# Degrees and first aggregation of a four-layer graph network in one stage by blocks of 512 source nodes

## The chip, the cores and the metric

The kernel runs on one core of one Trainium2 chip. The metric is the device time of one execution in microseconds, as the median of several runs. The engines are TensorE (PE; its weight loads are shown as PEld), VectorE (DVE), ScalarE (ACT), GpSimd (POOL) and SyncE (SP), which issues most DMA transfers.

## What is computed

A graph of N = 4096 nodes with 128 features passes through four layers. Each layer normalises the nodes, applies ReLU, and aggregates over the dense 4096x4096 float32 adjacency `adj` (64 MB). The change touches the first layer and what feeds the second:

```
h       = relu(layernorm(x))                       # before each layer
deg     = (adj + I).sum(axis=1)
d       = deg ** -0.5
support = h @ W0.T + b0
x       = x + d[:, None] * ((adj + I) @ (d[:, None] * support))      # layer 0
# layer 1: xw = relu(layernorm(x)) @ W1.T + b1, then mean and standard deviation of xw over all nodes,
#          then the same aggregation of (xw - mean) / std
# layer 2: graph attention; layer 3: signed attention with gated cells
```

Layer 0 needs the degree of a source before its scaled support can be multiplied. Layer 1 needs the first layer's result of all nodes before its batch norm is known.

## The kernel before

**Tiling.** P = 128, W = 512. There are T = 32 tiles of 128 nodes, and C = G = 8 groups of 512 (Q = 4 tiles). The transposed adjacency lies in DRAM as 64 units: unit (c, g) holds 512 destinations (chunk c) by 512 sources (group g), as a 128 x 2048 float32 block of 1 MB (8 KB for each partition). `ring` is an SBUF buffer of eight such slots. There are eight PSUM banks of 128 x 512 float32.

**Degree stage** (lines 329 to 336 on SP, `deg_body` on ACT, DVE and PE). SP loads the rows of `adj`, 32 tiles of 2 MB, into `ring`, four at a time. For each tile DVE sums the first half (line 780) and ACT the second (line 447); the sums go to `degp`. Beside it, chunk by chunk, DVE normalises x (`norm_in`, `norm_out`), PE turns the result (`turn`, line 1288), ACT keeps it as `hT` with ReLU (line 440), PE multiplies it by W0 with the bias as an extra product (lines 1322, 1323), and DVE keeps the support in `reg3` (line 783). When all 32 sums are there, DVE and ACT work out the degrees and the two vectors `dinv0`, `dinv1` (lines 791 to 798, root on ACT in line 455).

**First aggregation** (pass "agg0"; the second, "agg1", has the same code). SP loads the 64 units into the slots, chunk by chunk (`load`, line 350). ACT rounds a unit to the fast float32r format (`a_hi`, line 515), DVE takes the remainder (`a_lo`, line 874); the scaled support is split in the same way into `s_hi` and `s_lo` (`scale`, lines 811 to 813). PE multiplies in three terms, with the support as weights and the adjacency moving (lines 1411 to 1413), 12 matmuls of 512 columns for a unit, into two banks in turn. The identity's part is added by `own_rows`. After a chunk, ACT keeps the sum, PE turns it (`turn_sum`), DVE adds it to x (line 830) and normalises, PE turns and multiplies by W1 (`turn_h`, `project`, line 1327), ACT keeps the result in `reg3` (line 462) and DVE takes its statistics (line 838); all of that is written into the next chunk's units. The last chunk's part stands alone. Then the batch norm's mean and root (lines 847 to 851, root on ACT in line 525), and the second aggregation starts with `bn_norm`, `turn_bn` and `scale`.

**Later stages.** The attention stage ("gat", line 1445) multiplies unsplit float32 with the unit as weights, 16 products of 128 x 128 by 129 columns for a unit. The edge, norm and out passes follow; the change leaves them as they are.

**Order.** Every engine works through its own program in order and waits on semaphores; the order around the change is written out by hand. A wait of SP holds up every transfer behind it.

Of the kernel before, what the change touches and what calls it, by code (L numbers as in the profile page):

```python
# [8 lines left out]
AX = mybir.AxisListType  # L9
# [37 lines left out]

LN_STEPS = {"deg": 5, "agg0": 6, "agg1": 6, "gat": 11}
# [34 lines left out]


def over_chunks(eng, body):

    body(0, True)
    with eng.Fori(1, C) as c:
        body(c, False)


def build(nc, x_d, rows_d, cols_d, diag_d, w_d, gru_d, col_d, row_d, masks_d, lines_d, out_d):
    with ExitStack() as ctx:
# [88 lines left out]

        xw = reg3[:, :].rearrange("p (t f) -> p t f", f=P + 1)
# [63 lines left out]
        s_rows = [sem(f"row_tile_loaded{i}") for i in range(4)]  # L247
# [12 lines left out]
        s_ahi, s_alo = ({p: sem(f"{p}_unit_{what}") for p in ("agg0", "agg1")} for what in ("high", "low"))  # L260
        PASSES = ("agg0", "agg1", "gat", "edge", "norm", "out")
        s_mm = {p: sem(f"{p}_unit_multiplied") for p in PASSES}
        s_sum, s_turn = ({p: sem(f"{p}_{what}") for p in ("agg0", "agg1", "edge", "norm")}
# [33 lines left out]

        def loaded(p, c, g):

            n = c * G + g  # L300
            return s_unit[n % SLOTS[p]], arrival[p, n]
# [20 lines left out]
        def _(sp):  # L322
            sp.dma_start(x[:, :].rearrange("p (t f) -> p t f", f=P),
                         x_d.rearrange("(t p) f -> p t f", p=P)).then_inc(s_xin, 16)
            for dst, src in ((wts, w_d), (cols, col_d), (rows, row_d), (gru, gru_d), (diag, diag_d)):
# [12 lines left out]

            user = {}

            def load(p, n):

                slot = n % SLOTS[p]
                if slot in user:
                    sp.wait_ge(*unit_read(*user[slot]))
                else:
                    sp.wait_ge(s_degd, T - 3 + slot // 2)
                    sp.wait_ge(s_dega, T - 3 + slot // 2)
# [20 lines left out]
            for p in ("agg0", "agg1", "gat"):  # L369
                for n in range(C * G):  # L370
                    load(p, n)
# [57 lines left out]
        def _(act):  # L429
# [4 lines left out]
            def keep_hT(p, c, first, func):  # L434
                act.wait_ge(s_hturn[p], c + 1)
                if not first:
                    act.wait_ge(s_proj[p], c)
                elif p != "deg":
                    act.wait_ge(s_proj[NODE[NODE.index(p) - 1]], C)
                act.activation(hT[:, :], bank[3][:, :], func).then_inc(s_hT[p], 1)  # L440

            def deg_body(c, first):
                for s in range(4):
                    act.wait_ge(s_rows[s], c * 16 + 16)
                    if s or not first:
                        act.wait_ge(s_dega, c * 4 + s)
                    act.activation(work[:, 0:N // 2], ring[:, s * N + N // 2:(s + 1) * N], ACT.Copy,  # L447
                                   accum_out=degp[:, at(c, 2 * Q, 2 * s + 1, 1)]).then_inc(s_dega, 1)
                    if s == 0:
                        root("deg", c)  # L450
                    if s == 2:
                        keep_hT("deg", c, first, ACT.Relu)
            over_chunks(act, deg_body)
            act.wait_ge(s_degs, 3)
            act.activation(deg[:, 3 * T:5 * T], deg[:, T:3 * T], ACT.Sqrt).then_inc(s_degr, 1)


# [21 lines left out]
            for p in ("agg0", "agg1"):  # L479
# [7 lines left out]
                def keep_sum(p, c):  # L487
# [4 lines left out]
                    elif p == "agg1":  # L492
                        act.wait_ge(s_bnturn, C)
# [1167 lines left out]
```

## Time and profile before

| | us |
|---|---|
| median of 3 runs (2152.71 to 2156.17) | 2153.16 |
| profiled execution | 2154.86 |
| its span, first to last instruction | 2153.1 |
| PE busy in it | 1910.1 |
| DVE busy | 1652.7 |
| ACT busy | 1248.5 |

The profiled execution is the one from which all rows below come. Engine busy times are totals over stages with different limits; the stages have to be looked at one by one, with the windows view (busy time of each engine, granted clock of TensorE as a share of its full 2.4 GHz, busy share and rate of the DMA engines). Matmuls are pipelined: a record lasts longer than the distance to the next. Each unsplit float32 product is two records.

### The profile page before, as it was taken

To read this page: it belongs to the slowest core of one execution; us is meant where nothing else is said; L and a number is where in the kernel's file an instruction comes from. 1 tells how busy PE (TensorE), PEld (TensorE's weight loads), DVE (VectorE), ACT (ScalarE), POOL (GpSimd) and SP (SyncE) were. 2 spreads that over 40 slices of the span, in tenths; PEclk is the share of its full clock that TensorE was granted. 3 is DMA by queue.
4 is the path that set the end of the run, shared out by engine and by line. 5 is a ranking of instruction groups with operands and counts; after the bars stand their busy time and mean duration, and the time that the engine had idled before them with its cause. 6 is when DMAs were issued, how large, how long until landed. Compare 5 with 4: busy or idle time off the path is not lost.

```text
span 2153.1 us, 21391 instructions
## 1 busy us (share of the span) xinstructions
PE 1910.1 (89%) x7805; PEld 1162.6 (54%) x7805; DVE 1652.7 (77%) x2442; ACT 1248.5 (58%) x1393; POOL 0.8 (0%) x7
## 2 busy tenths in 40 slices
PE   2336999699988889899999959899999999999997
PEld 1224888478878888844444436544444444444443
DVE  4668999698868989976656553498898888988985
ACT  3445666356669898810000010298878788887873
POOL 0000000000000000000000000000000000000000
PEclk9999999899999999999999979999999999999998
DMA  9999999488866767678998658632342323323220
GB/s 389 429 429 360 338 337 340 178 296 320 321 254 233 254 220 251 226 282 299 322 331 299 238 228 295 206 113 98 118 141 84 126 99 112 111 104 127 101 75 11
DMA packets 81561, 489.48 MB, mean 227 GB/s; under 512 B 8449, under 2 KB 12546, under 8 KB 36402
## 3 DMA queue, kind: packets, MB, share of 16 engines
q1 hardware_dynamic: 77138, 485.94, 61.7%
q10 hardware_dynamic: 4320, 2.20, 0.3%
q8 instruction: 61, 1.00, 0.2%
q14 instruction: 42, 0.34, 0.1%
HBM read 452.36 MB, written 35.75 MB: 227 GB/s over the span
## 4 chain that ended last, share of the span: by engine, by line
PE 70%; DVE 15%; DMA 7%; ACT 6%; issue 2%; SPq 0%; DVEq 0%; ACTq 0%
PE bank L1599 25%; PE bank L1483 10%; DMA ring<-in_adj_rows 6%; PE bank L1411 5%; PE bank L1413 5%; PE bank L1412 5%; PE bank L1561 5%; PE bank L1445 4%; DVE work L1255 3%; ACT work L573 2%; ACT work L566 2%; DVE a_lo L874 2%; PE bank L1478 2%; DVE reg L1255 1%; PE bank L1288 1%
## 5 line engine op out<-in xcount | busy, mean ns | idle before, releaser
L1599 PE MATMUL bank<-work,reg 128*128 128x512 f32 x960 | 423.0, 596 | 17.3 <-DVE ring L1204 11.4
L1255 DVE TENSOR_TENSOR work<-work,ring 128x1536 f32<-128x1536 f32 x160 | 280.2, 1752 | 68.4 <-ACT work L696 67.4
L1599 PEld LDWEIGHTS bank<-work,reg 128*128 128x128 f32 x960 | 182.0, 191 | 246.6 <-issue 220.3
L874 DVE TENSOR_TENSOR a_lo<-ring,a_hi 128x2048 fp32r<-128x2048 f32 x128 | 290.8, 2288 | 31.4 <-ACT a_hi L515 30.5
L515 ACT ACTIVATE a_hi<-ring 128x2048 fp32r<-128x2048 f32 x128 | 244.2, 1913 | 76.4 <-PE bank L1413 76.4
L1445 PE MATMUL bank<-reg,ring 128*128 128x129 f32 x2048 | 244.9, 281 | 36.9 <-DVE ring L988 36.8
L1445 PEld LDWEIGHTS bank<-reg,ring 128*128 128x128 f32 x2048 | 238.7, 197 | 42.4 <-DVE ring L988 32.5
L1599 PE MATMUL bank<-reg 128*128 128x512 f32 x576 | 252.4, 592 | 0.0
L696 ACT ACTIVATE work<-work 128x1536 f32<-128x1536 f32 x160 | 235.3, 1471 | 26.1 <-DVE work L1233 26.1
L1483 PE MATMUL bank<-ring,reg 128*128 128x512 f32 x512 | 236.8, 605 | 0.0
L1411 PE MATMUL bank<-a_hi,s_hi 128*128 128x512 f32 x512 | 207.0, 404 | 21.2 <-DVE a_lo L874 21.2
L1413 PE MATMUL bank<-a_hi,s_lo 128*128 128x512 f32 x512 | 201.6, 394 | 0.0
L1412 PE MATMUL bank<-a_lo,s_hi 128*128 128x512 f32 x512 | 200.2, 391 | 0.0
L1599 PEld LDWEIGHTS bank<-reg 128*128 128x128 f32 x576 | 109.4, 190 | 137.8 <-issue 134.4
L1255 DVE TENSOR_TENSOR reg<-reg,ring 128x1536 f32<-128x1536 f32 x96 | 167.7, 1749 | 0.0
L988 DVE SCALAR_TENSOR_TENSOR ring<-ring,work 128x2048 f32<-128x2048 f32 x64 | 146.6, 2290 | 25.4 <-ACT work L573 25.2
L1483 PEld LDWEIGHTS bank<-ring,reg 128*128 128x128 f32 x512 | 92.0, 189 | 119.0 <-issue 119.0
L672 ACT ACTIVATE work<-reg,ne 128x512 f32<-128x512 f32 x224 | 152.5, 709 | 0.0
L696 ACT ACTIVATE reg<-reg 128x1536 f32<-128x1536 f32 x96 | 141.3, 1471 | 13.6 <-DVE reg L1233 13.6
L1561 PE MATMUL bank<-ring,reg 128*126 128x512 fp8e4 x512 | 117.0, 388 | 11.9 <-issue 8.3
L1411 PEld LDWEIGHTS bank<-a_hi,s_hi 128*128 128x128 f32 x512 | 97.3, 190 | 43.2 <-issue 24.9
L447 ACT ACTIVATE work<-ring 128x2048 f32<-128x2048 f32 x32 | 61.1, 1910 | 102.1 <-DMA ring<-in_adj_rows 102.1
(214 smaller groups left out, 2153.5 us busy)
## 6 DMA issues: line engine op xcount, KB each, us to landing
ring<-in_adj_units SPq DMA_DIRECT2D x320, 1024.0 KB, 4.9
ring<-in_adj_rows SPq DMA_DIRECT2D x32, 2048.0 KB, 17.0
masks<-work SPq DMA_DIRECT2D x64, 512.0 KB, 9.0
ring<-masks SPq DMA_DIRECT2D x64, 512.0 KB, 4.5
reg<-lines SPq DMA_DIRECT2D x8, 768.0 KB, 10.1
ring<-lines SPq DMA_DIRECT2D x8, 768.0 KB, 8.0
out<-ring ACTq DMA_DIRECT2D x8, 256.0 KB, 2.3
gru<-in_cells SPq DMA_DIRECT2D x1, 768.0 KB
```

The lines of the kernel that those rows point to most:

```text
L515: act.activation(a_hi[:, (g % 4) * UNIT:(g % 4 + 1) * UNIT], ring[:, ring_at(p, g)], ACT.Copy).then_inc(s_ahi[p], 1)
L672: last = act.activation(tiles(n)[:, k * W:(k + 1) * W], guard(c, k), ACT.Relu, bias=(ne0, ne1)[k][:, t:t + 1])
L696: act.activation(tiles(n), tiles(n), ACT.Exp, scale=-1.0).then_inc(s_exp, 1)
L874: dve.tensor_tensor(a_lo[:, ring_at(p, g)], ring[:, ring_at(p, g)], a_hi[:, (g % 4) * UNIT:(g % 4 + 1) * UNIT].bitcast(F32), ALU.subtract) ...
L1255: dve.tensor_tensor(tv, tv, spread(ring[:, ring_at("out", g, q * W, W)], HEADS, 1), ALU.mult).then_inc(s_y, 1)
L1411: pe.matmul(acc[:, :], sh, hi, start=begin, stop=False)
L1412: pe.matmul(acc[:, :], sh, lo, start=False, stop=False)
L1413: last = pe.matmul(acc[:, :], sl, hi, start=False, stop=end)
L1445: last = pe.matmul(gat_acc(c, i), y[:, q * W + i * P:q * W + (i + 1) * P], xw[:, m, :], start=m == 0 and i % 2 == 0, stop=m == T - 1 and i ...
L1483: last = pe.matmul(nacc[:, :], reg1[:, t * P:(t + 1) * P], ring[:, ring_at("edge", g, q * W, W, c=c)], start=t == 0, stop=t == T - 1)
L1561: last = pe.matmul(bank[c % 2][0:VCOLS, :], table[:, t * VCOLS:(t + 1) * VCOLS], mask[:, q * W:(q + 1) * W], start=t == 0 and table is vp, ...
L1599: last = pe.matmul(bank[1 + k][:, :], h, tiles(c * T + t)[:, k * W:(k + 1) * W], start=t == 0, stop=t == T - 1)
```

## The change

The degree stage and the first aggregation become one stage of eight rounds. Round g loads the four row tiles of source group g as eight halves of 1 MB into the eight slots (DVE sums the even, ACT the odd slots), and then the eight units (c, g), c = 0 to 7, each into the slot whose half has been summed. When the four tiles are summed, DVE works out their degrees (`degrees`) and scales the group's support into `reg1`. PE then multiplies each unit unsplit, with the adjacency as weights and the scaled support as the moving operand; chunk c's sums stay in bank c over all rounds. The identity's part is four products with `ident`. The result is already destination by feature, so the sum isn't turned. The rows of round g + 1 go into a slot when its unit has been multiplied.

The supports of chunks 0 to 3 are made ahead of round 0, those of chunks 4 to 7 between its first four units. In round 7 the rest of the layer follows each chunk by its own loop (DVE adds and normalises from bank c, PE turns and multiplies two and three chunks behind). The load of the gated cells' weights moves behind the first eight row halves, under a semaphore of its own. `over_chunks`, the branch "agg0" of the aggregation loop, its `keep_sum`, `turn_sum`, `own_rows`, split and `scale` fall away. The second aggregation keeps its form.

```diff
 SP
-            for s in range(4):
-                sp.dma_start(ring[:, s * N:(s + 1) * N], rows_d[s * P:(s + 1) * P, :]).then_inc(s_rows[s], 16)
-            with sp.Fori(1, C) as c:
-                for s in range(4):
-                    sp.wait_ge(s_degd, c * 4 + (s - 3))
-                    sp.wait_ge(s_dega, c * 4 + (s - 3))
-                    sp.dma_start(ring[:, s * N:(s + 1) * N], rows_d[at(c, W, s * P, P), :]).then_inc(s_rows[s], 16)
+            for g in range(G):
+                for slot in range(G):
+                    t, half = g * Q + slot // 2, slot % 2
+                    if g:
+                        sp.wait_ge(s_mm["agg0"], block_unit(g - 1, slot) + 1)
+                    sp.dma_start(ring[:, slot * UNIT:(slot + 1) * UNIT],
+                                 rows_d[t * P:(t + 1) * P, half * UNIT:(half + 1) * UNIT]).then_inc(s_rows[slot], 16)
+                if g == 0:
+                    sp.dma_start(gru[:, :], gru_d).then_inc(s_gru, 16)
+                for c in range(C):
+                    sp.wait_ge(s_dega if c % 2 else s_degd, g * Q + c // 2 + 1)
+                    n = c * G + g
+                    sp.dma_start(ring[:, c * UNIT:(c + 1) * UNIT],
+                                 cols_d[n * P:(n + 1) * P, :]).then_inc(s_unit[c], 16)
 ACT
+            root("deg", 0)
+            for c in range(C):
+                if c == Q:
+                    degree_root(0)
+                if c + 1 < C:
+                    root("deg", c + 1)
+                if c < Q:
+                    row_sum(c)
+                support_hT(c)
+                support_keep(c)
+            for g in range(1, G):
+                for q in range(Q):
+                    row_sum(g * Q + q)
+                degree_root(g)
+            for c in range(C):
+                if c > 2:
+                    project_keep("agg0", c - 3)
+                if c > 1:
+                    layer_hT(c - 2)
+                root("agg0", c)
 DVE
+            for c in range(C):
+                s = Steps(dve, s_ln["deg"], LN_STEPS["deg"], c)
+                norm_in(s, c)
+                if c:
+                    dve.wait_ge(s_hturn["deg"], c)
+                s.inc(norm_out(s, "deg", c, c + 1))
+                s.done()
+                if c < Q:
+                    row_sum(c)
+                if c == Q:
+                    degrees(0)
+            for g in range(1, G):
+                for q in range(Q):
+                    row_sum(g * Q + q)
+                degrees(g)
+            for c in range(C):
+                s = Steps(dve, s_ln["agg0"], LN_STEPS["agg0"], c)
+                dve.wait_ge(s_mm["agg0"], block_unit(G - 1, c) + 1)
+                for q in range(Q):
+                    xq = x[:, c * W + q * P:c * W + (q + 1) * P]
+                    last = dve.scalar_tensor_tensor(xq, bank[c][:, q * P:(q + 1) * P],
+                                                    dinv0[:, c * Q + q:c * Q + q + 1], xq, ALU.mult, ALU.add)
+                s.link(last)
+                norm_in(s, c)
+                if c > 3:
+                    layer_stats(c - 4)
+                if c > 1:
+                    dve.wait_ge(s_hturn["agg0"], c - 1)
+                s.inc(norm_out(s, "agg0", c, c + 1, layer_hn(c)))
 PE
+            def block(g, c):
+                pe.wait_ge(s_scale["agg0"], g + 1)
+                pe.wait_ge(s_unit[c], 16 * (g + 1))
+                for q in range(Q):
+                    for i in range(Q):
+                        o, t = bank[c][:, i * P:(i + 1) * P], g * Q + q
+                        last = pe.matmul(o, ring[:, c * UNIT + q * W + i * P:c * UNIT + q * W + (i + 1) * P],
+                                         reg1[:, t * P:(t + 1) * P], start=t == 0 and i == 0,
+                                         stop=t == T - 1 and i == Q - 1)
+                    if q == 0 and g == c:
+                        for i in range(Q):
+                            t = c * Q + i
+                            pe.matmul(bank[c][:, i * P:(i + 1) * P], ident[:, :], reg1[:, t * P:(t + 1) * P],
+                                      start=False, stop=False)
+                last.then_inc(s_mm["agg0"], 1)
+            for c in range(Q):
+                support(c)
+            for g in range(G):
+                for c in range(C):
+                    block(g, c)
+                    if g == 0 and c < C - Q:
+                        support(Q + c)
+                    if g == G - 1 and c > 2:
+                        layer_project(c - 3)
+                    if g == G - 1 and c > 1:
+                        layer_turn(c - 2)
```

`support` turns a chunk's norm, waits for ACT's `hT` and makes the eight products of the support. `degrees(g)` does lines 791 to 798 for four columns, and the scaling of line 811 into `reg1`.

## Rows read from the trace of the kernel before

**Rows 1.** Windows: length; busy us (records) of PE, PEld, DVE, ACT, POOL; clock; DMA share; GB/s.

```profile
40.00:160.00 120.00, 41.79 (x120) 28.23 (x120) 76.23 (x121) 53.63 (x63) 0.00 (x0) 1.00 1.01 428
164.00:194.00 30.00, 15.96 (x52) 11.62 (x52) 22.52 (x27) 16.28 (x14) 0.00 (x0) 1.00 1.01 421
200.00:380.00 180.00, 176.65 (x818) 143.58 (x818) 164.85 (x199) 118.05 (x83) 0.00 (x0) 1.00 0.90 333
390.00:407.00 17.00, 5.46 (x15) 2.77 (x15) 9.98 (x28) 8.79 (x8) 0.00 (x0) 0.52 0.07 28
```

**Rows 2.** Instructions in order of time (start, us, engine, line), PE at the aggregations' borders.

```profile
182.81 0.77 PE L1411 MATMUL bank<-a_hi,s_hi 128*128 128x512 f32 x1 [7.03 <-DVE a_lo L874]
...
185.09 0.63 PE L1413 MATMUL bank<-a_hi,s_lo 128*128 128x512 f32 x1
...
406.90 0.77 PE L1411 MATMUL bank<-a_hi,s_hi 128*128 128x512 f32 x1 [2.43 <-DVE a_lo L874]
```

**Rows 3.** Order of time, PE in the attention stage, records without a gap merged.

```profile
658.27 13.98 PE L1445 MATMUL bank<-reg,ring 128*128 128x129 f32 x122 [2.89 <-DVE ring L988]
```

**Rows 4.** The view of line 350, the unit loads.

```profile
L350 SPq DMA_DIRECT2D ring<-in_adj_units x320: 327/328/705, 160.9 to 2072.4; - x160
...
DMA to landing us min/median/max: 4.7/4.9/17.0
```

**Rows 5.** Order of time, end of the degree stage on ACT and DVE.

```profile
172.28 1.91 ACT L447 ACTIVATE work<-ring 128x2048 f32<-128x2048 f32 x1 [2.41 <-DMA ring<-in_adj_rows]
...
174.10 0.18 ACT L447 ACTIVATION_READ_ACCUMULATOR work<-ring  x1
...
176.52 0.18 DVE L791 TENSOR_TENSOR reg<-reg 128x32 f32<-128x32 f32 x1
...
177.55 0.55 DVE L796 RECIPROCAL reg<-reg 128x64 f32<-128x64 f32 x1 [0.32 <-ACT reg L455]
...
178.47 0.69 DVE L811 TENSOR_TENSOR hn<-reg,dinv 128x512 f32<-128x512 f32 x1
```

**Rows 6.** Windows for PE alone: length, busy us (records), clock, DMA share, GB/s.

```profile
634.70:639.80 5.10, 5.05 (x23) 0.50 0.00 0
...
388.00:388.50 0.50, 0.45 (x4) 1.00 1.20 475
390.50:391.00 0.50, 0.00 (x0) 0.65 1.08 459
```

**Rows 7.** The page's DMA issues: tile, queue, count, size.

```profile
gru<-in_cells SPq DMA_DIRECT2D x1, 768.0 KB
```

**Rows 8.** Order of time, DVE at the start of the kernel.

```profile
17.85 0.86 DVE L748 BATCH_NORM_STATS2 stats<-x 128x6 f32<-128x128 f32 x4
...
19.42 2.29 DVE L780 TENSOR_REDUCE reg<-ring 128x1 f32<-128x2048 f32 x1
```

**Rows 9.** Order of time, the last chunk of the first aggregation and the batch norm.

```profile
389.28 1.11 DVE L830 SCALAR_TENSOR_TENSOR x<-bank,dinv,x 128x128 f32<-128x128 f32 x4
390.42 0.87 DVE L748 BATCH_NORM_STATS2 stats<-x 128x6 f32<-128x128 f32 x4
...
392.57 1.11 DVE L761 TENSOR_SCALAR hn<-x,mv,rstd 128x128 f32<-128x128 f32 x4
...
393.74 1.12 PE L1288 MATMUL bank<-ident,hn 128*128 128x128 f32 x4 [5.29 <-DVE hn L761]
...
399.70 0.20 ACT L525 ACTIVATE bnmv<-bnmv 128x1 f32<-128x1 f32 x1 [1.35 <-DVE bnmv L848]
```

**Rows 10.** Order of time, one chunk's support in the degree stage.

```profile
162.26 1.11 PE L1288 MATMUL bank<-ident,hn 128*128 128x128 f32 x4 [6.06 <-DVE hn L761]
...
169.30 0.58 ACT L440 ACTIVATE hT<-bank 128x512 f32<-128x512 f32 x1
...
169.93 0.79 PE L1322 MATMUL bank<-reg,ones 1*128 1x128 f32 x2 [6.56 <-ACT hT L440]
...
174.99 0.80 PE L1323 MATMUL bank<-wts,hT 128*128 128x128 f32 x2
```

More of the change, by code:

```diff
@@ L246, in build @@
         s_const, s_xin = sem("constants_loaded"), sem("x_loaded")
-        s_rows = [sem(f"row_tile_loaded{i}") for i in range(4)]
+        s_rows = [sem(f"row_half_loaded{i}") for i in range(G)]
+        s_gru = sem("cell_weights_loaded")
         s_unit = [sem(f"unit_loaded{i}") for i in range(G)]
@@ L432, in root @@
                 act.activation(rstd[:, Q:2 * Q], rstd[:, 0:Q], ACT.Sqrt).then_inc(s_root[p], 1)
[L434 to L455, printed above, removed]
             def project_keep(p, c):
@@ new lines, in degrees @@
+            def degrees(g):
+                s = Steps(dve, s_degs, DEG_STEPS, g)
+                dve.wait_ge(s_degd, (g + 1) * Q)
+                dve.wait_ge(s_dega, (g + 1) * Q)
+                tiles_ = slice(g * Q, (g + 1) * Q)
+                parts = degp[:, :].rearrange("p (t h) -> p h t", h=2)
+                d = [deg[:, i * T + g * Q:i * T + (g + 1) * Q] for i in range(5)]
+                both = deg[:, :].rearrange("p (s t) -> p s t", t=T)[:, :, tiles_]
+                s.link(dve.tensor_tensor(d[0], parts[:, 0, tiles_], parts[:, 1, tiles_], ALU.add))
+                s.link(dve.tensor_scalar(d[0], d[0], 1.0, None, ALU.add))
+                dve.tensor_scalar(d[2], d[0], 1.0e-30, None, ALU.max)
+                s.inc(dve.scalar_tensor_tensor(d[1], d[0], 0.0, d[0], ALU.is_equal, ALU.add))
+                dve.wait_ge(s_degr, g + 1)
+                s.link(dve.reciprocal(both[:, 5:7, :], both[:, 3:5, :]))
+                dve.scalar_tensor_tensor(dinv0[:, tiles_], d[0], 0.0, both[:, 5, :], ALU.not_equal, ALU.mult)
+                s.link(dve.scalar_tensor_tensor(dinv1[:, tiles_], d[0], 0.0, both[:, 6, :], ALU.is_gt, ALU.mult))
+                s.done()
+                dve.wait_ge(s_pkeep["deg"], g + 1)
+                dve.tensor_tensor(per_tile(reg1[:, g * W:(g + 1) * W]), per_tile(reg3[:, g * W:(g + 1) * W]),
+                                  spread(dinv0[:, tiles_], P), ALU.mult).then_inc(s_scale["agg0"], 1)
@@ L1316, in project @@
                 pe.wait_ge(s_hT[p], c)
-                if p == "deg":
-                    if not (isinstance(c, int) and c == 1):
-                        pe.wait_ge(s_pkeep[p], c - 1)
-                    for q in range(Q):
-                        o = bank[4][:, q * P:(q + 1) * P]
-                        pe.matmul(o, ones[0:1, :], rows[0:1, 0:P], start=True, stop=False)
-                        last = pe.matmul(o, hT[:, q * P:(q + 1) * P], w0t, start=False, stop=True)
-                elif p == "agg0":
-                    pe.wait_ge(s_pkeep["deg"], C)
-                    pe.wait_ge(s_pkeep[p], c - 1)
-                    last = pe.matmul(bank[4][:, :], w1t, hT[:, :], start=True, stop=True)
-                elif p == "agg1":
+                if p == "agg1":
                     pe.wait_ge(s_pkeep["agg0"], C)
@@ L1346, in project, with support @@
                 last.then_inc(s_proj[p], 1)
-            def deg_body(c, first):
-                turn_h("deg", c + 1)
-                project("deg", c + 1)
-            pe.wait_ge(s_ln["deg"], LN_STEPS["deg"])
-            turn(bank[3], hn).then_inc(s_hturn["deg"], 1)
-            project("deg", 1)
-            with pe.Fori(2, C + 1) as c:
-                turn_h("deg", c)
-                project("deg", c)
+            def support(c):
+                pe.wait_ge(s_ln["deg"], (c + 1) * LN_STEPS["deg"])
+                if c:
+                    pe.wait_ge(s_hT["deg"], c)
+                turn(bank[6], hn).then_inc(s_hturn["deg"], 1)
+                pe.wait_ge(s_hT["deg"], c + 1)
+                if c:
+                    pe.wait_ge(s_pkeep["deg"], c)
+                for q in range(Q):
+                    o = bank[7][:, q * P:(q + 1) * P]
+                    pe.matmul(o, ones[0:1, :], rows[0:1, 0:P], start=True, stop=False)
+                    last = pe.matmul(o, hT[:, q * P:(q + 1) * P], w0t, start=False, stop=True)
+                last.then_inc(s_proj["deg"], 1)
```

231 lines of the change are left out of this document (115 added, 116 removed).

## The prediction

> **What bounds the kernel now.** I read the windows by stage first [rows 1]. From 40 to 160 us, in the degree stage, the 16 DMA engines are busy without a gap and move 428 GB/s, while TensorE is busy a third of the time: this stage is bound by its 64 MB of rows. From 200 to 380 us, in the first aggregation, TensorE is busy 177 of 180 us and DMA at 0.90: bound by TensorE. From 390 to 407 us DMA stands still and TensorE has 5.5 us of work: the serial chain of the last chunk and of the batch norm. Then the instructions in order of time fix the borders [rows 2]: the first aggregation's first matmul at 182.8 us, the second aggregation's at 406.9. Everything behind 406.9 us is left alone by the change (it waits for the same finished chunk and for units already in the ring), so the question is only where that border goes. The work it covers is 128 MB of loads, which at the saturated rate of the unit loads, 421 GB/s [rows 1], is 2.49 us for each of 128 loads of 1 MB, 319 us. With what lies ahead of the first load and behind the last unit (some 10 and 20 us) the border can hardly come before 350 us; if the change loses 57 us in gaps, nothing is gained.
>
> **Removed.** 64 units of 12 matmuls of 512 columns (818 records in 180 us [rows 1], 0.22 us each, 2.6 a unit), the split on ACT and DVE, the turning of the sums, and the pause between the stages. None of that is a gain by itself: it is replaced by the following.
>
> **Matmuls, added.** A unit now takes 16 unsplit f32 products of 128x128 by 128 columns, with the adjacency as weights. The same form is in the later attention stage, where 122 records start within 13.7 us, 0.1133 us each, at full clock with no gap [rows 3]; each product is two records, and 128 columns instead of 129 make it 0.1124. A unit costs 32 x 0.1124 = 3.60 us, 1.0 more than before. Eight units and the four identity products of one of them (8 records, 0.9 us) are 29.7 us a round.
>
> **The round.** The change makes eight rounds, one for each block of 512 sources. In a round PE's units cannot begin before all four row tiles of the block are summed, because the scaled sources need the degrees. The last row half goes into the buffer that the last unit of the round before reads. So from the end of that unit, E, a chain runs in which PE has nothing:
> - SP, released by the matmul, issues the last half: 0.1; it lands 4.9 us after its issue, as a single unit load does [rows 4].
> - ACT sums it: 1.91, with the read of the accumulator 2.0 from 172.28 to 174.28 [rows 5].
> - The degree chain and the scaling, 176.52 to 179.16, is 2.64 us before [rows 5], with ACT's root in it. The reciprocal shrinks from 64 to 8 columns (about 0.4 less): 2.25. Three hand-overs of 0.1.
>
> Together 9.5 us. Queued behind are, on SP, the eight unit loads (they need only the sums and follow at 2.49 us each, the first landing at E + 7.4, ahead of PE's start) and behind these the next rows, which wait for units to be read anyway; on PE everything. The gap also costs clock: after the last activity at 388.5 us the granted clock falls at about 390.7, 2.2 us later, and when matmuls come back at 634.7 they run 5.1 us at half clock, 23 records instead of 45, 2.5 us lost [rows 6]. The first aggregation's start lost less: from 182.81 on its records last 0.63 us up to the one of 185.09 [rows 2]; half of 2.7 us, 1.3, is lost. I take 2.0, with 1.3 and 2.5 as ends. Drain of the last matmul 0.15. Round: 9.45 + 29.7 + 2.0 + 0.15 = **41.3 us**, ends 40.5 and 42. DMA needs 16 x 2.49 = 39.8 us in a round, so it just fits: it has no gap except around the last half.
>
> The Trainium skill ("DMA: Bandwidth & Descriptors", section "Where 436 GB/s comes from") holds that loads from HBM are bound by the core's share of it, about 358 GB/s. The trace of before disagrees, with 428 and 421 GB/s over long stretches; by the page's figure a load would be an estimated 2.93 us and a round 46.9, bound by DMA.
>
> **The start.** Before, PE and ACT did the support of eight chunks hidden under the row loads. Now block 0 needs the supports of chunks 0 to 3 in ACT's order: root of c+1, row sum c, hT, keep. DVE's first norm begins at 17.85 us before [rows 8]; the 768 KB of cell weights [rows 7] no longer go ahead of the constants, 1.8 us at 428 GB/s: 16.05. Norm 3.3 (390.42 to 393.7 [rows 9]), row sum 2.29 [rows 8], next norm's first half 1.6, root: first "root of c+1" done at 23.4. Then ACT waits inside each turn: root 0.2, sum 2.0, hT 0.6, PE's support matmuls 169.93 to 175.8 = 5.9 us, keep 0.65 (as hT, from PSUM), hand-overs 0.2 [rows 5, 10] = 9.55. Before, these 5.9 us lay under the loads of four tiles, 8 MB at 428 GB/s or 19.6 us; now they are on the path: 23.4 + 4 x 9.55 = 61.6. The degree root stands behind the fourth keep in ACT's queue, so root 0.25, reciprocal and scaling 1.2: block 0 starts at about **63 us**. The 5.9 us are at half clock: the column of the granted clock reads 1.00 in this stage, but its four transposes take 1.11 us [rows 10], as they do at 393.74 where the clock is 0.52 [rows 1, 9]. At full clock they would be 2.9, and the start 51.
>
> In round 0 the other four supports stand between the units: turn 0.4, hT 0.8, matmuls 2.9 at full clock, 4.1 each, nothing hides them on PE. Round 0: 29.7 + 2.15 + 4 x 4.1 = 48.3, E = 111.5. If the clock falls within them they are 7.7 each, and the four units behind them some 3.4 longer: 28 us more.
>
> **The end.** Rounds 1 to 6 end at 111.5 + 6 x 41.3 = 359.3; round 7 starts at 368.8, its first unit ends at 374.5. Now the last chunk's chain is needed for all eight chunks in a row: on DVE, combining with x, statistics, root, norm is 4.45 us (389.28 to 393.7 [rows 9]), for the last four with a batch statistic in it 4.8. PE has about 5.0 for unit, project and turn, so the two run side by side, the norm of chunk 7 ends at 374.5 + 4 x 4.45 + 4 x 4.8 = 411.5. From there on it is as before: 393.7 to 399.9, 6.2 us to the batch norm's root [rows 9], and 7.0 from it to the first matmul of the second aggregation [rows 2]: **424.7 us**, against 406.9. That is +17.8. The profiled execution took 2154.86 us for a span of 2153.1, 1.7 above the median of 2153.16; against the latter the forecast is **2171 us**.
>
> **The rivals.** *The clock stays up.* If the pauses left the clock at its full level, the supports at the start would take 2.9 (-12), the units no 2.0 at a start (-2 in rounds 0 and 7, and 1.5 in each of six, as DMA's 39.8 becomes the limit: -13). 424.7 - 25 = 399.7, 7 us ahead of before: 2146. It decides from the point where the clock reads 1.00 through these pauses and at the start; [rows 6] speak against it, the column's 1.00 in the degree stage for it. *Only the early supports are quick* (PE busier in them than before, or ACT freed earlier): -12, 2159. *Loads are slower.* From 200 to 380 us 333 GB/s at a share of 0.90 would be 370 GB/s at full share, 2.83 us a load [rows 1]; then DMA's 45.3 us is the round, 7 x 4.0 = 28 more: 2199. For it: row halves now come in pieces of 8 KB out of rows of 16 KB, which no row shows. Against it: 164 to 194 us, where pieces of 8 KB queue without gap, 421 GB/s. The page's rule above is this rival's harder form, 7 x 5.6 = 39 us more, 2210. *The clock falls among round 0's supports:* +28, 2199. For it: 5.9 us of such matmuls did not lift the clock before [rows 10].
>
> **How the numbers follow.** Forecast 2171 (its own range 2159 to 2182: rounds 7 x -0.8 to +0.7, start and end together 6 either way) 0.50; clock up throughout 0.10; early supports quick 0.12; slower loads 0.12, of which the harder form 0.03; round 0 cold 0.16. The cases overlap at their edges. I leave out part of the clock's case and the harder form of the slower loads: range 2148 to 2200. About 0.2% (4.3 us) is what a measurement can tell from no change: faster 0.12 (the clock, and it together with quick supports), within 0.12 (parts of either, a shorter round), slower 0.76.
>
> **What would show it.** Right: eight bursts of f32 matmuls spaced 41 us, each behind a pause of 9 to 10 us whose releaser is the scaling on DVE, with 3 to 5 us of half clock at its head; first burst at 63 us; the second aggregation's first matmul near 425. Wrong: bursts 45 us apart with a full DMA share (loads bind), or pauses below 6 us (the last half lands sooner, or the chain is shorter), records other than 0.112 us apart, or a first burst near 50.

## The result, and the profile after

The changed kernel takes **2180.62 us** (median, 2179.08 to 2185.17), 1.0128 times the kernel before, interval 1.011 to 1.0146: 27.5 us slower. The profiled execution took 2181.74 us for a span of 2179.9; before it was 2154.86 for 2153.1.

The forecast put everything on one border, the second aggregation's first matmul, and left what lies behind it alone. That held: from the border to the end of the span it is 433.28 to 2179.9, 1746.6 us, and before 406.9 to 2153.1, 1746.2. So the 26.8 us of the span lie ahead of the border, where the forecast looked for 17.8.

Order of time, PE in the changed kernel (start, us, engine, line; in brackets PE's idle time and what ended it). It answers to the borders in [rows 2]; L1411 is the unsplit product of a unit, two records each, so a unit is x32.

```profile
60.79 2.04 PE L1411 MATMUL bank<-reg,ring 128*128 128x128 f32 x8 [2.06 <-issue]
...
67.79 0.60 PE L1339 MATMUL bank<-ident,hn 128*128 128x128 f32 x4
...
72.31 5.36 PE L1411 MATMUL bank<-reg,ring 128*128 128x128 f32 x32
...
82.03 3.74 PE L1411 MATMUL bank<-reg,ring 128*128 128x128 f32 x32
...
90.37 5.12 PE L1411 MATMUL bank<-reg,ring 128*128 128x128 f32 x32
...
99.84 16.08 PE L1411 MATMUL bank<-reg,ring 128*128 128x128 f32 x128
125.61 7.20 PE L1411 MATMUL bank<-reg,ring 128*128 128x128 f32 x40 [9.68 <-DVE reg L828]
...
133.54 24.28 PE L1411 MATMUL bank<-reg,ring 128*128 128x128 f32 x216
168.81 9.70 PE L1411 MATMUL bank<-reg,ring 128*128 128x128 f32 x72 [10.99 <-DVE reg L828]
...
378.47 13.32 PE L1411 MATMUL bank<-reg,ring 128*128 128x128 f32 x96 [9.31 <-DVE reg L828]
...
433.28 0.76 PE L1504 MATMUL bank<-a_hi,s_hi 128*128 128x512 f32 x1 [2.43 <-DVE a_lo L934]
```

Here are the bursts that the forecast described: eight of them, the first at 60.79, each later one behind a pause of 9.3 to 11.3 us that the scaling on DVE (L828) ends. Within a burst 216 records take 24.28 us; with the last one's own 0.27 taken off that is 0.1117 us from start to start, where the forecast worked out 0.1124 from [rows 3]. The heads are slow: 40 records in 7.20 us where 4.7 would do.

Windows of all engines, the same kernel: length, busy us of PE, PEld, DVE, ACT and POOL, granted clock, DMA share, GB/s. They answer to the stages in [rows 1].

```profile
0.00:60.80 60.80, 29.71 (x91) 21.25 (x91) 26.34 (x126) 13.96 (x23) 0.84 (x7) 1.00 0.86 335
60.80:116.00 55.20, 52.38 (x344) 47.85 (x344) 14.52 (x45) 11.06 (x17) 0.00 (x0) 0.91 0.38 130
125.60:157.80 32.20, 32.19 (x264) 32.02 (x264) 6.86 (x3) 4.67 (x5) 0.00 (x0) 0.92 1.00 408
157.80:168.80 11.00, 0.02 (x1) 0.00 (x0) 3.98 (x9) 3.56 (x5) 0.00 (x0) 0.67 0.96 382
...
424.00:433.30 9.30, 2.23 (x10) 1.28 (x9) 6.81 (x12) 7.70 (x6) 0.00 (x0) 0.70 0.00 0
```

Read the last two columns first. In a round after the first (125.6 to 168.8) DMA has no gap worth the name, while PE works three quarters of the time. In round 0 (60.8 to 116) it is the other way round: PE works and DMA stands at 0.38, which is 34 us of transfer time thrown away, for every buffer is full and each waits for its unit. Before, DMA ran without a gap from 40 to 160 us and at 0.90 from 200 to 380 [rows 1].

One pause in order of time, the same kernel: the last row half of a block goes out (SPq), ACT sums it, DVE makes degrees and scaled sources.

```profile
157.85 0.33 SPq L336 DMA_DIRECT2D ring<-in_adj_rows  x1
...
164.55 1.91 ACT L456 ACTIVATE work<-ring 128x2048 f32<-128x2048 f32 x1 [5.41 <-DMA ring<-in_adj_rows]
...
166.66 0.16 DVE L818 TENSOR_TENSOR reg<-reg 128x4 f32<-128x4 f32 x1 [4.46 <-ACT work L456]
...
168.07 0.69 DVE L828 TENSOR_TENSOR reg<-reg,dinv 128x512 f32<-128x512 f32 x1
```

The chain is the forecast's, link by link: 6.7 us from issue to ACT's start (forecast 4.9 to the landing and a hand-over of 0.1), 2.1 for the sum, 2.1 for degrees and scaling. This is one of the long pauses: over the seven of them the time from issue to ACT's start goes from 5.0 to 7.0 us.

Windows for PE alone, the same kernel: length, busy us and records, granted clock, DMA share, GB/s.

```profile
62.00:63.00 1.00, 1.00 (x6) 1.00 0.00 0
72.00:73.00 1.00, 1.00 (x9) 0.89 0.12 49
73.00:74.00 1.00, 1.00 (x7) 0.50 0.00 0
...
161.00:161.50 0.50, 0.00 (x0) 1.00 0.98 393
161.50:162.00 0.50, 0.00 (x0) 0.54 1.05 410
```

The clock falls in the pause (161.5, PE idle since 157.8), as [rows 6] said it would, and a burst begins at the lower level. It also falls at 72.9, under a unit, right behind a support: that was one of the rivals.

### The profile page after: what moved, and what is told of

Read it like the earlier page. It is cut to its first block, busy times and chain, and to the rows that moved or that the text cites. A ratio compares the mean times of both kernels' runs of the same rounds, so it can differ in the third digit from the quotient of the medians.

```text
span 2179.9 us, 23460 instructions
## 1 busy us (share of the span) xinstructions
PE 1967.5 (90%) x9053; PEld 1259.8 (58%) x9053; DVE 1503.1 (69%) x2403; ACT 1128.5 (52%) x1335; POOL 0.8 (0%) x7
## 3 DMA queue, kind: packets, MB, share of 16 engines
q8 instruction: 71, 1.16, 0.2%
## 4 chain that ended last, share of the span: by engine, by line
PE 75%; DVE 13%; ACT 7%; DMA 2%; issue 2%; SPq 0%; DVEq 0%; ACTq 0%
PE bank L1691 25%; PE bank L1411 12%; PE bank L1575 10%; PE bank L1653 5%; PE bank L1535 4%; DVE work L1306 3%; PE bank L1504 3%; PE bank L1506 2%; PE bank L1505 2%; DMA ring<-in_adj_rows 2%; ACT work L606 2%; ACT work L599 2%; PE bank L1570 2%; DVE reg L1306 1%; ACT work L602 1%
## 5 line engine op out<-in xcount | busy, mean ns | idle before, releaser
L1411 PE MATMUL bank<-reg,ring 128*128 128x128 f32 x2048 | 254.6, 290 | 73.7 <-DVE reg L828 71.7
L1411 PEld LDWEIGHTS bank<-reg,ring 128*128 128x128 f32 x2048 | 251.8, 206 | 75.3 <-DVE reg L828 73.0
L1535 PEld LDWEIGHTS bank<-reg,ring 128*128 128x128 f32 x2048 | 240.3, 198 | 40.9 <-DVE ring L1039 31.0
L806 DVE TENSOR_REDUCE reg<-ring 128x1 f32<-128x2048 f32 x32 | 73.1, 2284 | 187.8 <-DMA ring<-in_adj_rows 187.8
L934 DVE TENSOR_TENSOR a_lo<-ring,a_hi 128x2048 fp32r<-128x2048 f32 x64 | 145.9, 2289 | 18.1 <-ACT a_hi L555 17.6
L555 ACT ACTIVATE a_hi<-ring 128x2048 fp32r<-128x2048 f32 x64 | 122.2, 1913 | 41.6 <-PE bank L1506 41.6
L1284 DVE TENSOR_SCALAR work<-reg,e 128x512 f32<-128x512 f32 x256 | 114.6, 480 | 1.1 <-issue 1.1
```

Of the source, the lines that this page charges most:

```text
L555: act.activation(a_hi[:, (g % 4) * UNIT:(g % 4 + 1) * UNIT], ring[:, ring_at(p, g)], ACT.Copy).then_inc(s_ahi[p], 1)
L934: dve.tensor_tensor(a_lo[:, ring_at(p, g)], ring[:, ring_at(p, g)], a_hi[:, (g % 4) * UNIT:(g % 4 + 1) * UNIT].bitcast(F32), ALU.subtract) ...
L1284: last = dve.tensor_scalar(tiles(n)[:, k * W:(k + 1) * W], arg, e6[:, t * SCORES + k:t * SCORES + k + 1], 0.0, ALU.subtract, ALU.max)
L1411: last = pe.matmul(o, ring[:, c * UNIT + q * W + i * P:c * UNIT + q * W + (i + 1) * P], reg1[:, t * P:(t + 1) * P], start=t == 0 and i == ...
L1535: last = pe.matmul(gat_acc(c, i), y[:, q * W + i * P:q * W + (i + 1) * P], xw[:, m, :], start=m == 0 and i % 2 == 0, stop=m == T - 1 and i ...
```

## The experiments

Two theories were written down. **A**: the loss is the serial reuse of the buffers (a pause of about 10 us a round with DMA busy but the wrong load in the way), plus the cold start behind it, plus a start in which the supports stand on the path. **B**, a rival that differs from experiment to experiment; in 1 to 3 it is that the loads, and not this chain, set the round. All ratios are to the kernel before.

**1. Keep PE busy in the pause.** Behind the last unit of each round but the last, 36 products of zeros go into bank 7; what is computed stays the same (the tile `zeros` is set up elsewhere).

```diff
                     block(g, c)
+                    if c == C - 1 and g < G - 1:
+                        for i in range(36):
+                            pe.matmul(bank[c][:, 0:P], zeros[:, :], reg1[:, 0:P], start=False, stop=False)
```

> The changed kernel, with 36 products of a zero tile (72 records, 8.1 us) added into bank 7 behind the last unit of rounds 0 to 6, so that TensorE works through most of each pause; the sums get zeros added and no load changes. Theory A (the round is PE's: units, half-clock start, chain of the last row half, sum and degrees): the half-clock starts of rounds 1 to 7, 1.3 to 2.5 us each, go, rounds fall from 42.1 to about 40.2, in all 13 us: 2167 us. Theory B (the round is the loads': 16 MB in it at a DMA share of 0.95 to 1.02): units end 2 us earlier, the last half still has to queue, the pause grows by what the burst loses: at most 4 us in all, 2177 to 2181 us.

Measured: 2170.6 us, ratio 1.0086 [1.0065, 1.0106]. Order of time, PE:

```profile
124.82 4.73 PE L1413 MATMUL bank<-reg,ring 128*128 128x128 f32 x40 [1.47 <-DVE reg L830]
...
165.64 8.30 PE L1413 MATMUL bank<-reg,ring 128*128 128x128 f32 x72 [3.04 <-DVE reg L830]
...
245.58 17.08 PE L1413 MATMUL bank<-reg,ring 128*128 128x128 f32 x136 [1.99 <-DVE reg L830]
...
328.45 25.50 PE L1413 MATMUL bank<-reg,ring 128*128 128x128 f32 x200 [3.47 <-DVE reg L830]
...
423.39 0.77 PE L1509 MATMUL bank<-a_hi,s_hi 128*128 128x512 f32 x1 [2.43 <-DVE a_lo L936]
```

Most heads are warm, that is, they start at full clock: 40 records in 4.73 us instead of 7.20, 72 in 8.30 instead of 9.70. Two are not: in the bursts at 245.58 and 328.45 the granted clock reads 0.50 from 246 to 249 and from 328 to 334 us. The mean round falls from 42.14 to 40.98 us, 1.16 of the 2.0 that the cold start was held to cost; the border comes 9.9 us earlier. The time lies between the two theories' times and nearer to A's: the cold start is real, but something takes back 0.8 a round. Experiment 3 shows what.

**2. Lighten the row loads.** From round 1 on, slots 0 to 6 load a quarter of their row half, so the last half finds the queue nearly empty. The degrees are then not the matrix's.

```diff
-                    sp.dma_start(ring[:, slot * UNIT:(slot + 1) * UNIT],
-                                 rows_d[t * P:(t + 1) * P, half * UNIT:(half + 1) * UNIT]).then_inc(s_rows[slot], 16)
+                    size = UNIT // 4 if g and slot < G - 1 else UNIT
+                    sp.dma_start(ring[:, slot * UNIT:slot * UNIT + size],
+                                 rows_d[t * P:(t + 1) * P, half * UNIT:half * UNIT + size]).then_inc(s_rows[slot], 16)
```

> The changed kernel, but from round 1 on the row halves of slots 0 to 6 are loaded to a quarter (0.25 MB instead of 1 MB), so the degrees are not the matrix's; sums, waits and the last half are as they were. 13 us of loads fewer in each of seven rounds. Both theories let the last half land 4.9 us after its issue instead of 5 to 6.7. Theory A: rounds 42.1 to about 41.2, 5 to 8 us in all, 2173 us, and the pause falls to 9.4 us. Theory B in its pure form (only loads count): the rounds would fall by several us each, 2150 us or less.

Measured: 2172.64 us, ratio 1.0082 [1.0066, 1.0099]. Order of time, PE:

```profile
166.47 10.48 PE L1412 MATMUL bank<-reg,ring 128*128 128x128 f32 x72 [9.18 <-DVE reg L829]
...
207.68 13.94 PE L1412 MATMUL bank<-reg,ring 128*128 128x128 f32 x104 [9.28 <-DVE reg L829]
```

Every pause but the first (9.8) is now 9.2 to 9.3 us and the mean round 41.09: these are the numbers forecast for the full kernel, 9.45 and 41.3, and the time is theory A's 2173, not the 2150 or less of a round that only loads set. The mean time from the issue of the last half to ACT's start falls from 6.04 us to 4.96, though the eight unit loads still go out behind it. So it is the row halves ahead of it that hold it up, and the forecast had the round right for a load without them.

**3. Both edits together.** As in 2, the degrees are not the matrix's.

> Both edits together: the degrees are not the matrix's (row halves to a quarter from round 1 on), and zero products run in the pauses. Theory A: the two gains add, 13 and 6, 2161 us. Theory B: what the zero products could not give while the loads bound them they give now: 2 us a round more than the light rows alone, also 2160 us, and far more than the sum of what each gave by itself.

Measured: 2159.6 us, ratio 1.0022 [1.0012, 1.0032]. Order of time, PE:

```profile
163.93 8.30 PE L1414 MATMUL bank<-reg,ring 128*128 128x128 f32 x72 [1.39 <-DVE reg L831]
...
242.04 15.45 PE L1414 MATMUL bank<-reg,ring 128*128 128x128 f32 x136 [1.30 <-DVE reg L831]
...
320.38 22.60 PE L1414 MATMUL bank<-reg,ring 128*128 128x128 f32 x200 [1.28 <-DVE reg L831]
...
411.71 0.77 PE L1510 MATMUL bank<-a_hi,s_hi 128*128 128x512 f32 x1 [2.43 <-DVE a_lo L937]
```

The two theories gave times too close to tell apart here (2161 and 2160), so the rounds have to decide. The mean round is 39.13, 3.01 below the changed kernel's, while the single edits gave 1.16 and 1.05. With the loads light, the zero products are worth 41.09 - 39.13 = 1.96 a round: the 2.0 of the forecast. Against experiment 1 the mean round is 1.86 shorter. Of that, 1.1 is the last half's landing (6.19 us from issue to ACT's start in experiment 1, 5.09 here), the same 1.1 that light loads gave without zero products. The rest is the clock: the bursts of 136 and 200 records take 15.45 and 22.60 us here, and 17.08 and 25.50 in experiment 1, 4.5 us in six rounds or 0.76 in each. So what took back the 0.8 is mainly a clock that fell all the same at two burst heads of experiment 1 (behind 1.99 and 3.47 us without work); the queue grew by less than 0.2 (6.19 against 6.04). There was little more to win there in any case, for DMA's own limit is near: 16 loads at 2.49 are 39.8 us, and one round of experiment 1, from 205.81 to 245.58, took 39.77.

The Trainium skill ("TensorE: Matmul & The Clock Gate", section "HAM oscillation — how this bites in real kernels") describes bursts of matmuls that start at half clock each time, because a wait for loads lies between them; these runs agree, at about 2 us a burst (the wait here is for a load, its sum and the scaling).

**4. The same products, but two stages.** All rows, degrees and supports first, then all 64 units; unsplit products and eight banks as in the change.

```diff
                     if g:
-                        sp.wait_ge(s_mm["agg0"], block_unit(g - 1, slot) + 1)
+                        sp.wait_ge(s_dega if half else s_degd, t - Q + 1)
...
+            for g in range(G):
                 for c in range(C):
-                    sp.wait_ge(s_dega if c % 2 else s_degd, g * Q + c // 2 + 1)
+                    if g:
+                        sp.wait_ge(s_mm["agg0"], block_unit(g - 1, c) + 1)
+                    else:
+                        sp.wait_ge(s_dega if c % 2 else s_degd, T - Q + c // 2 + 1)
...
-            for c in range(Q):
+            for c in range(C):
                 support(c)
```

> One part alone: unsplit f32 units in the order of the change, eight banks and the layer at the end, but not one stage: all row halves, sums, degrees and supports go first (a slot is reloaded when it is summed), then the 64 units. My theory: rows end at about 172 us, the first unit starts at 176 and the units take 64 x 3.6 + 7.2 + 2, the end as in the changed kernel: second aggregation at about 437, 2185 us; so that loading rows and units in one stage is worth some 4 us as it stands, and unsplit products account for the loss. Rival (the one stage is worth the row loads that it lays beside the products): 2215 us or more. Other rival (the pauses cost more than they hide): 2175 us or less.

Measured: 2187.18 us, ratio 1.0151 [1.0134, 1.0168]. Order of time, PE:

```profile
177.47 2.05 PE L1405 MATMUL bank<-reg,ring 128*128 128x128 f32 x8 [7.38 <-DMA ring<-in_adj_units]
...
437.88 0.77 PE L1496 MATMUL bank<-a_hi,s_hi 128*128 128x512 f32 x1 [2.43 <-DVE a_lo L928]
```

and the window of its units, all engines:

```profile
178.00:414.00 236.00, 236.00 (x2089) 234.42 (x2088) 23.23 (x109) 5.35 (x13) 0.00 (x0) 1.00 0.83 303
```

This splits the change in two. With stages apart the first unit comes 5.3 us earlier than the first aggregation of before (177.47 against 182.81 [rows 2]), but from it to the border it is 260.4 us instead of 224.1: PE works without a gap for 236 us. Unsplit products and what goes with them therefore cost 36.3 - 5.3 = 31.0 us at the border, and putting the two stages into one gives back 437.88 - 433.28 = 4.6. The overlap that the change was made of is worth 4.6 us as it stands, as the theory said (437 and some 4); 2215 and 2175 us are out.

**5. An earlier start.** Only the supports of chunks 0 and 1 ahead of round 0, the other six between its units, and the four row sums moved ahead on ACT and DVE (PE's part is shown).

```diff
-            for c in range(Q):
+            for c in range(2):
                 support(c)
...
-                    if g == 0 and c < C - Q:
-                        support(Q + c)
+                    if g == 0 and c < C - 2:
+                        support(2 + c)
```

> The changed kernel with another order at the start: only the supports of chunks 0 and 1 ahead of round 0 and the other six between its first units, and the row sums of block 0 ahead of ACT's waits for the second support. The loads are as they were. Theory (the first 60.8 us are a serial chain of ACT and PE, not the loads): the first unit starts at about 38 us, round 0 has two supports more (9 us), its end comes at 101 instead of 115.9: 2165 us. Rival (the loads set the start, or DVE and ACT with their sums): no change, 2180 us.

Measured: 2167.67 us, ratio 1.0061 [1.0044, 1.0078]. Order of time, PE:

```profile
37.50 2.05 PE L1418 MATMUL bank<-reg,ring 128*128 128x128 f32 x8 [2.99 <-DMA ring<-in_adj_units]
...
112.81 7.03 PE L1418 MATMUL bank<-reg,ring 128*128 128x128 f32 x40 [9.60 <-DVE reg L833]
...
420.31 0.77 PE L1511 MATMUL bank<-a_hi,s_hi 128*128 128x512 f32 x1 [2.43 <-DVE a_lo L941]
```

The first unit comes 23.3 us earlier, the second round 12.8 and the border 13.0: 10.5 us are lost in round 0, 9.0 of them to the two supports moved among the units at 4.5 each and most of the rest to a clock that falls behind four supports instead of three; the 12.8 that are left go through the six rounds undiminished. The theory had 2165; the rival, no change at 2180, is out.

**6. Row halves in buffers of their own.** On top of 5, seven buffers that the stage leaves unused (four in `work`, two in `reg2`, one in `reg4`) take the row halves. The rows of block g+1 load and are summed during round g, and a unit's buffer takes the next unit as soon as it has been read.

```diff
+            def load_row(k):
+                if k >= ROW_SLOTS:
+                    sp.wait_ge(*row_summed(k - ROW_SLOTS))
...
+            for g in range(1, G):
                 for c in range(C):
-                    sp.wait_ge(s_dega if c % 2 else s_degd, g * Q + c // 2 + 1)
...
+                    load_unit(g, c)
+                    if g + 1 < G:
+                        load_row((g + 1) * 2 * Q + c)
```

> The changed kernel with the start of the run above, and with seven buffers of their own for the row halves, so that the rows of a block are loaded and summed during the round before and a unit's buffer is reloaded with the next unit at once; ACT's sums write onto their own input. Nothing is left out. Theory (with the chain of the last half taken out of the round, what is left is the larger of 16 MB of loads, 39.8 to 41.5 us, and 30 us of products): loads run without a gap from the start, 128 loads end at about 345 us, the second aggregation starts at about 370: 2118 us, faster than both kernels. Rival (rounds stay as long because PE waits for single units and falls to half clock): 2155 to 2165 us.

Measured: **2121.12 us, ratio 0.9843 [0.9826, 0.9859]**, faster than both kernels. Order of time, PE:

```profile
36.99 2.05 PE L1450 MATMUL bank<-reg,ring 128*128 128x128 f32 x8 [2.50 <-DVE reg L864]
...
186.64 3.81 PE L1450 MATMUL bank<-reg,ring 128*128 128x128 f32 x32 [1.26 <-DMA ring<-in_adj_units]
...
372.41 0.77 PE L1543 MATMUL bank<-a_hi,s_hi 128*128 128x512 f32 x1 [2.43 <-DVE a_lo L973]
```

a window of all engines:

```profile
20.00:320.00 300.00, 262.09 (x2019) 247.04 (x2018) 103.55 (x194) 74.98 (x95) 0.00 (x0) 0.96 1.01 424
```

and PE's waits from 20 to 345 us (us in total, times, longest):

```profile
PE bank L1450 <- DMA ring<-in_adj_units: 18.1, 19, 1.3
PE bank L1450 <- DVE reg L864: 13.8, 5, 2.8
```

The pauses of 9 to 11 us are gone. What PE still waits for is a unit load, 1.3 us at the longest, and the scaling (L864): 2.5 us ahead of round 0 and 2.8 ahead of each of the last four rounds. DMA has no gap for 300 us. The time is close to the theory's 2118, and the rival, 2155 or more, is out. The border comes 60.9 us ahead of the changed kernel's. Of these, 13.0 are experiment 5's earlier start; the buffers on top of it gave 420.31 - 372.41 = 47.9. The places that the 60.9 came from can be read from the windows: 34 us of idle DMA in round 0 (0.62 of 55.2), 7 ahead of it (a share of 0.86 up to 60.8 us, 0.98 in this run), and six rounds that fall from 42.14 to DMA's 39.8, 14 us; together 55. Counted by bytes moved instead of by busy share, the three give about 8, 38 and 17 us, 63 in all. The Trainium skill ("DMA: Bandwidth & Descriptors", section "Where 436 GB/s comes from") gives about 358 GB/s as what binds loads from HBM, and beside it a measured transfer at 425; this run moved 424 for 300 us, so it agrees with the second figure, and the measurement decides.

**7. Supports without their bias products.** The changed kernel without the one-row product that adds the bias ahead of each support product; the first layer's bias is left out.

```diff
-                    pe.matmul(o, ones[0:1, :], rows[0:1, 0:P], start=True, stop=False)
-                    last = pe.matmul(o, hT[:, q * P:(q + 1) * P], w0t, start=False, stop=True)
+                    last = pe.matmul(o, hT[:, q * P:(q + 1) * P], w0t, start=True, stop=True)
```

> The changed kernel without the bias products of the supports (eight one-row records for each chunk; the bias of the first layer is left out). At the start four supports lose 8 records of 0.36 us each at half clock, 2.9 us: first unit at 49 instead of 60.8. In round 0 four supports lose 8 records of 0.21 us: 6.6 us. Theory A (the one-row products let the clock fall in round 0): the three falls, 1.6 us each, go as well, round 0 takes 55.1 - 6.6 - 4.8 = 43.7 us. Theory B (the supports' turns and waits are enough): the falls stay, round 0 takes 48.5 us, with half clock at the head of two or three units.

Measured: 2150.9 us, ratio 0.9985 [0.9975, 0.9995]. Order of time, PE:

```profile
45.74 2.05 PE L1410 MATMUL bank<-reg,ring 128*128 128x128 f32 x8 [2.06 <-issue]
...
55.47 3.74 PE L1410 MATMUL bank<-reg,ring 128*128 128x128 f32 x32
...
73.03 14.46 PE L1410 MATMUL bank<-reg,ring 128*128 128x128 f32 x128
...
405.33 0.77 PE L1503 MATMUL bank<-a_hi,s_hi 128*128 128x512 f32 x1 [2.43 <-DVE a_lo L934]
```

and round 0 as a window of PE alone:

```profile
45.70:87.50 41.80, 39.01 (x312) 1.00 0.68 244
```

Two things are in it. The support costs 5.4 us a chunk on the path instead of 9.0, so round 0 starts 15 us earlier. And round 0 lasts 41.8 us, not 55.1: of these 13.3 us, some 9 are the supports' shorter stretches between units (2.3 us each instead of 4.5 to 4.8), and 4.6 the clock, which no longer falls in this round (granted 1.00, units of 3.74, the last 128 records in 14.46 instead of 16.08). Theory A had the falls right (43.7 us; theory B's 48.5 is out); both had the bias products too cheap, 2.9 us a chunk at the start and 1.7 between units, where 3.6 and 2.2 were measured. Whether it is the one-row products or the longer stretch without a unit (4.5 us, now 2.3) that lets the clock fall was not separated.

**8. The same in the kernel of experiment 6.** Again the first layer's bias is left out.

> The version with the row halves in buffers of their own, again without the bias products (the bias of the first layer is left out). In the changed kernel that edit brought 28 us (2180 to 2151). Theory (here the loads alone set the stage from 13 to 343 us): the first rounds get shorter on TensorE by 20 us or more and the units of rounds 3 to 6 wait that much longer; the second aggregation still starts at about 372: 2119 to 2122 us. Rival (TensorE's work or the start still counts): 2105 us or less.

Measured: 2117.78 us, ratio 0.9829 [0.9813, 0.9846]. Windows of all engines, and the border in order of time:

```profile
20.00:320.00 300.00, 238.82 (x1957) 229.65 (x1956) 103.83 (x194) 75.41 (x95) 0.00 (x0) 0.98 1.01 425
```

```profile
371.30 0.76 PE L1542 MATMUL bank<-a_hi,s_hi 128*128 128x512 f32 x1 [2.42 <-DVE a_lo L973]
```

PE has 23 us less to do in these 300 us than in experiment 6, and the border moves 1.1: there the loads alone set the pace, as the theory said. (The medians differ by 3.3 us, a little more than the theory allowed; 2.2 of that lies behind the border, where the two kernels are the same.) What was worth 28 us at the border in the changed kernel (433.28 to 405.33) is worth 1 once DMA has no gap. This is a change's price depending on the bound it meets.

## Why the prediction was right, and where it was off

The direction, the place and the mechanism were right: slower, by a border that moves later while all behind it stays, through eight bursts, seven of them behind a chain that runs from the last reader of a buffer to the scaled sources. The forecast was 2171 us, the time 2180.6. Against the border, 424.7 forecast and 433.28 measured, the 8.6 us come out as follows. (Two slips in the sums are too small to matter: the chain adds up to 9.55 where 9.45 is used, and start and round 0 to 111.3 where 111.5 is used.)

| step | forecast | measured | difference |
|---|---|---|---|
| first unit starts at | 63 | 60.79 | -2.2 |
| round 0 | 48.3 | 55.1 | +6.8 |
| first pause | 9.45 | 9.68 | +0.2 |
| rounds 1 to 6, each | 41.3 | 42.14 | +5.0 |
| start of round 7 to the border | 55.9 | 54.8 | -1.1 |

The terms that came out too long took 12.0 us, and two that came out short gave 3.3 back: that much of the closeness is luck.

**The start.** The order of time on ACT and DVE in the changed kernel shows the forecast's chain: the root of one chunk to the next is 32.22 to 41.23, 9.01 us (forecast 9.55), and the degree root and reciprocal stand behind the fourth of them.

```profile
32.22 0.20 ACT L436 ACTIVATE rstd<-rstd 128x4 f32<-128x4 f32 x1
...
40.74 0.60 ACT L475 ACTIVATE reg<-bank 128x512 f32<-128x512 f32 x1 [5.95 <-PE bank L1401]
...
41.23 0.20 ACT L436 ACTIVATE rstd<-rstd 128x4 f32<-128x4 f32 x1
...
59.26 0.20 ACT L463 ACTIVATE reg<-reg 128x8 f32<-128x8 f32 x1
59.49 0.20 DVE L823 RECIPROCAL reg<-reg 128x8 f32<-128x8 f32 x1 [6.42 <-ACT reg L463]
```

Reading the speed of the supports from their rows and not from the clock's column (1.00 here too) was right: they took 5.9 us each, as forecast (ACT waits 5.95 for them in the rows above), and the rival of quick early supports falls.

**Round 0** is the term that failed most, with 6.8 us. Each support between units took 4.5 to 4.8 us, not 4.1 (1.9 in all). The rest is the clock: the head of the first unit lost 2.5 us instead of 2.0 (40 records to 67.79, 7.0 us, where 4.5 would do), and during or behind three of the four supports the clock fell, so that units took 5.36 and 5.12 us instead of 3.74 and the last 128 records 16.08 instead of 14.46 (1.6 + 1.4 + 1.6). The rival "the clock falls among round 0's supports" was right about the event and wrong about its price: it charged 28 us for supports and units that stay at half speed, and a unit lifted the clock again each time, so it cost 4.6. It should have been a term of the sum with some part of its price. Experiment 7, where these falls are gone, agrees with the size.

**The round** failed in its step "it lands 4.9 us after its issue, as a single unit load does". Rounds 1 to 6 were 0.84 us too long on average, and the pauses that end them 0.88 (10.33 on average, forecast 9.45). The row gives the median of all unit loads of the kernel before; here the last half stands behind other row halves, and in the pause shown 6.7 us go by until ACT can begin. Over these six pauses it is 6.04 on average where the forecast had 5.0 with the hand-over; in two of them it is 5.0 to 5.1, as forecast, in the other four 6.2 to 7.0. The sentence that DMA's 39.8 us "just fits" into 41.3 was true as an average and hid this: at 39.8 us of work in 41.3, DMA often still had a queue at the moment when the one load that matters was issued. Experiment 2 takes the queue away and gets the forecast's numbers (pause 9.2 to 9.3, round 41.09). The cold start of 2.0 was right: experiments 2 and 3 differ by 1.96 a round. So were the products (0.1117 measured, 0.1124 forecast) and the rest of the chain, which together came within 0.2 us.

**The other rivals.** The clock that stays up is out: it fell in every pause (granted 0.62 to 0.74 over each of the seven), and experiment 1, which holds it up in most of them, gives 9.9 us at the border where that rival had 13 for the rounds (its other 12 are the supports at the start). Slower loads, at 370 GB/s, are out: 408 GB/s in a round with the share at 1.00, and 424 in experiment 6. **The end**, with all eight chunks' norms in a row on DVE, came within 1.1 us; its last 9.3 us (424 to 433.3) are serial as before, with PE busy for 2.2 of them, as in the last stretch of [rows 1].

What the prediction did not ask is where the change leaves something lying. It said that the border "can hardly come before 350 us" by the loads, and priced the gap of 75 us to its forecast step by step, but did not say that the gap came from the buffers' shared use and not from the idea. Experiment 6 closes most of it (372.41), 48 us by buffers of their own for the row halves and 13 by the earlier start.

## What to carry to other kernels

When one set of buffers alternates between two contents, price the chain from the last reader of the old content to the first use of the new, once a round, and take the landing time of the load in that chain from a queue as full as it will be there, not from a load that goes out alone. Read the DMA share stretch by stretch: a share of 0.38 in the first round and of 1.00 in the others told more of what could be won than any engine's busy time, and giving the loads that unlock a round buffers of their own won most of it (48 of 61 us; an earlier start won the other 13). Before shortening an engine's work, see which resource has no gap: the same edit was worth 28 us at the border in one kernel and 1 us in the other.

## What the runs showed of the hardware that was not expected

- The clock fell later than in the kernel before: [rows 6] have it falling about 390.7 with PE's last activity at 388.5, here at 161.5 with PE's last activity at 157.8. In experiment 1 it fell at about 327.9, in a pause of 3.47 us, and at about 245.8, just behind one of 1.99, but not around one of 3.04.
- In round 0 it fell at 72.9, with PE busy throughout the windows from 72 to 74, behind a support with one-row products; without the one-row products and with a shorter support it did not fall in round 0 at all (experiment 7).
- The column of the granted clock reads 1.00 from 62 to 63 us although only 6 records fall into it, against 7 in a window that reads 0.50 and 9 in one that reads 0.89. Ahead of the first change that this trace shows (72.9 us) the column reads 1.00 over slow records and quick ones; there the spacing of the records tells the clock.
- 16 DMA engines moved 424 GB/s for 300 us, with two kinds of loads taking turns (pieces out of rows, and whole units), beside 262 us of PE's work.
